# A transformer block on one core: tiling changes priced double in the planned order, narrow diagonal work of two head pairs in shared banks, four exp buffers

## The chip, the cores and the metric

One core of a Trainium2 chip runs the kernel. Its engines are TensorE (PE: matmuls, with PEld for its weight loads), VectorE (DVE), ScalarE (ACT), GpSimd (POOL) and SyncE (SP, which issues the DMAs). The metric is the device time of one launch in microseconds; lower is better.

## What is computed

A "macaron" block over x of 4 sequences x 2048 tokens x 256 channels, all in float32:

```python
x = x + 0.5 * ffn(layernorm(x))          # 256 -> 1024 -> 256, exact GELU
x = x + attention(layernorm(x))          # 16 heads of 16, causal, softmax
x = x + 0.5 * ffn(layernorm(x))          # the same FFN weights

# attention
kqv = x @ W_attn + b_attn                # k, q, v: 16 heads x 16
att = softmax(where(causal, q @ k.T / 4, -inf))
y = (att @ v) @ W_proj + b_proj
```

## The kernel before

**Tiling.** The 8192 tokens are 16 blocks of 512 (four to a sequence). Attention of a block goes in four steps, one for each group of four heads, so there are 64 steps `s`. Step `s` works on block `n = s // 4`, which is block `qb = n % 4` of its sequence, and reads keys of `4 * (qb + 1)` tiles of 128. The four heads of a group are two head pairs `p`. The two heads of a pair lie in rows 0 to 63 and 64 to 127 of TensorE's array and run beside each other ("rows" tiling, `u` is the head).

**What a step does.** First a row maximum: for each 128 queries `i`, each chunk of 512 keys `c` and each pair `p`, an item `M` computes scores of both heads into two neighbouring PSUM banks (L898), adds a causal mask with four small matmuls in the diagonal chunk (L905), and VectorE reduces them to maxima (L717). A step later the scores are made again, transposed: an item `S` for each key tile `kt` and pair `p` (L920) fills two banks, ScalarE takes the exp with the maximum already folded in (L793, into `pw`), GpSimd zeroes the triangle of the diagonal tiles (L620), and an item `PV` for each `kt` multiplies by v for all four heads into a bank of its own (L936), each head in 32 columns of the array ("PV" tiling). In the diagonal block the widths are 512, 384, 256 and 128 columns. A head's part of an item fills at most one bank. There are 1280 items `M`, 1280 `S` and 640 `PV`.

**The FFN and the projections** run in halves of 256 tokens with the whole array ("all" tiling). Each factor is split into a high and a low part of float32r, and a product is three matmuls (L809). Up projection `U` (four a half, two of 128 hidden channels each), GELU on ScalarE (`gel`, four slots), the cast to the high part on VectorE (`C`, L683), the low part on GpSimd (L614), down projection `D` (four a half, one bank that is held from the first to the last). `gh` and `gl` hold the eight hidden tiles of a half: the cast of pair `i` waits for down projection `i - 4` (L681). Transposes are L805.

**Banks.** Seven PSUM banks form a ring that all items but `PV` share. `M`, `S` and `O` need two neighbouring ones, the others one. Before an item TensorE waits until the earlier users of its banks have been drained (`wait_drained`).

**Exp buffers.** `pw` has `PSLOTS = 3` slots of two heads x 512. The exp of score item `i` waits for the `PV` that reads item `i - 3` (L792).

**The order.** `plan` writes each engine's order of items before the kernel is built. It simulates all engines with costs for each item. At each free moment of an engine it takes, among the items whose inputs are ready and whose banks are free, the one with the earliest due time (L339). Due times are laid out along the 64 steps (`STEP_COST`). Two of its rules matter here: a change of tiling costs TensorE `SWITCH` (L356), and ScalarE doesn't go back to exps before all four GELU items of a half are done (L332), as each function needs its table loaded. `COST` and `AFTER` hold the durations and the latency until others may go on.

## Time and profile before

| | us |
|---|---|
| median of three runs | 3003.08 |
| lowest, highest | 2994.63, 3006.07 |
| the profiled execution | 2998.2 |
| its span, first to last instruction | 2996.5 |

The page of the profile gives busy time by engine, the span in 40 slices, the chain that ended last, and the costliest groups of instructions. The mean granted clock of TensorE is 0.967 of full speed. A matmul's duration in a row is its latency; matmuls overlap, so what they cost is read from the distance of their starts.

### The profile page before, as it was taken

The numbers are of one execution on the slowest core, as the hardware profiler recorded it, in microseconds if no ns is written. First come the engines' busy times: TensorE is split into PE (matmuls) and PEld (weight loads), VectorE is DVE, ScalarE is ACT, GpSimd is POOL, SyncE is SP. The second block draws the span as 40 slices with busy tenths as digits, with TensorE's granted clock in tenths as the row PEclk, the third lists the DMA queues.
The fourth block names the chain that finished last, engine by engine and source line by source line (L and its number), as shares of the span: only waits on it lengthen the run. The fifth ranks groups of instructions, "written<-read, shape, count | busy, mean of one in ns | idle before, by whom it ended". The sixth has DMA issues, their size and how long they took to land.

```text
span 2996.5 us, 53527 instructions
## 1 busy us (share of the span) xinstructions
PE 2657.7 (89%) x20416; PEld 1616.9 (54%) x20416; DVE 1892.2 (63%) x2540; ACT 1636.3 (55%) x2232; POOL 1000.5 (33%) x1265
## 2 busy tenths in 40 slices
PE   4999998888999998988899999988889999998886
PEld 4656555544576655544466565554446665554344
DVE  5566766775366676776446667676635767667641
ACT  1345555555645556556654556556565455655564
POOL 6424332231354324133144524232216442332013
PEclk9889999999999999999999999999999999999998
DMA  2211101000111011000011111010101111001000
GB/s 69 45 34 23 37 12 23 26 12 12 37 27 44 17 33 23 19 19 12 12 48 31 29 23 30 20 26 12 23 14 35 48 23 37 12 12 30 12 8 8
DMA packets 57092, 76.19 MB, mean 25 GB/s; under 512 B 11664, under 2 KB 31760, under 8 KB 56848
## 3 DMA queue, kind: packets, MB, share of 16 engines
q1 hardware_dynamic: 56848, 72.78, 10.1%
q8 instruction: 172, 2.82, 0.4%
q14 instruction: 72, 0.59, 0.1%
HBM read 11.93 MB, written 8.39 MB: 7 GB/s over the span
## 4 chain that ended last, share of the span: by engine, by line
PE 76%; ACT 9%; DVE 8%; issue 4%; POOL 1%; DMA 0%; SPq 0%; ACTq 0%; POOLq 0%; DVEq 0%
PE ring L809 33%; PE pvb L936 17%; PE ring L920 11%; PE ring L898 10%; ACT pw L793 7%; DVE part L717 6%; PE ring L805 3%; PE ring L905 2%; ACT gel L785 1%; ACT L793 1%; POOL xn L600 1%; DVE gh L683 1%; DVE xs L691 0%; DMA b2b<-in_L_ffn_b 0%; DVE dnl L708 0%
## 5 line engine op out<-in xcount | busy, mean ns | idle before, releaser
L717 DVE TENSOR_REDUCE part<-ring 128x2 f32<-128x1024 f32 (+3 forms) x1280 | 1331.7, 1062 | 578.4 <-PE ring L905 302.0
L793 ACT ACTIVATE pw<-ring 128x1024 f32<-128x1024 f32 (+3 forms) x1280 | 1120.7, 896 | 875.4 <-PE ring L920 784.9
L620 POOL TENSOR_SCALAR_AFFINE_SELECT pw<-pw 128x256 f32<-128x256 f32 x512 | 208.1, 410 | 1514.1 <-ACT pw L793 1511.9
L920 PE MATMUL ring<-qring,kbuf 64*128 64x512 f32 (+3 forms) x2560 | 560.5, 436 | 130.4 <-ACT pw L793 69.1
L898 PE MATMUL ring<-kbuf,qring 64*128 64x512 f32 (+3 forms) x2560 | 566.6, 438 | 115.7 <-ACT pw L793 62.7
L936 PE MATMUL pvb<-pw,vall 128*17 128x512 f32 (+3 forms) x5120 | 610.3, 549 | 23.1 <-ACT pw L793 18.4
L898 PEld LDWEIGHTS ring<-kbuf,qring 64*128 64x128 f32 x2560 | 259.3, 190 | 458.1 <-issue 155.0
L920 PEld LDWEIGHTS ring<-qring,kbuf 64*128 64x128 f32 x2560 | 251.2, 187 | 445.7 <-ACT pw L793 184.9
L614 POOL TENSOR_TENSOR gl<-gel,gh 128x512 fp32r<-128x512 f32 x256 | 336.9, 1327 | 138.0 <-DVE gh L683 138.0
L809 PE MATMUL ring<-w2h,gh 128*128 128x256 f32 x1024 | 313.3, 306 | 1.1 <-issue 0.6
L809 PE MATMUL ring<-xfh,w1h 128*128 128x256 f32 x1024 | 296.0, 289 | 7.6 <-DVE xfl L675 5.9
L683 DVE CAST gh<-gel 128x512 fp32r<-128x512 f32 x256 | 173.6, 680 | 197.2 <-ACT gel L785 196.5
L785 ACT ACTIVATE gel<-ring,b1c 128x256 f32<-128x256 f32 x512 | 213.8, 471 | 149.2 <-PE ring L809 148.6
L809 PE MATMUL ring<-xfl,w1h 128*128 128x256 f32 x1024 | 289.6, 283 | 0.0
L809 PE MATMUL ring<-xfh,w1l 128*128 128x256 f32 x1024 | 289.0, 282 | 0.0
L809 PE MATMUL ring<-w2l,gh 128*128 128x256 f32 x1024 | 288.7, 282 | 0.0
L809 PE MATMUL ring<-w2h,gl 128*128 128x256 f32 x1024 | 287.7, 281 | 0.0
L600 POOL TENSOR_SCALAR xn<-xs,mv,rstd 128x256 f32<-128x256 f32 x192 | 239.4, 1251 | 9.6 <-PE ring L805 3.5
L809 PEld LDWEIGHTS ring<-w2h,gh 128*128 128x128 f32 x1024 | 193.7, 189 | 69.3 <-issue 60.6
L809 PEld LDWEIGHTS ring<-xfh,w1h 128*128 128x128 f32 x1024 | 196.1, 191 | 20.1 <-DVE xfl L675 9.0
L809 PEld LDWEIGHTS ring<-xfl,w1h 128*128 128x128 f32 x1024 | 196.3, 192 | 0.0
L809 PEld LDWEIGHTS ring<-xfh,w1l 128*128 128x128 f32 x1024 | 196.1, 191 | 0.0
(86 smaller groups left out, 2547.9 us busy)
## 6 DMA issues: line engine op xcount, KB each, us to landing
kbuf<-dnh SPq DMA_DIRECT2D x128, 128.0 KB
qring<-dnh SPq DMA_DIRECT2D x128, 128.0 KB
xs<-in_L_attn_x SPq DMA_DIRECT2D x16, 512.0 KB, 3.9
kbuf<-dnl SPq DMA_DIRECT2D x64, 128.0 KB
qring<-dnl SPq DMA_DIRECT2D x64, 128.0 KB
out<-xs SPq DMA_DIRECT2D x16, 512.0 KB, 2.9
vall<-in_L_ffn_w SPq DMA_DIRECT2D x2, 1024.0 KB, 6.6
qring<-mhl SPq DMA_DIRECT2D x128, 8.0 KB
```

What stands on the lines that cost most here:

```text
L600: nc.gpsimd.tensor_scalar(xn[:, o, t, :], xs[:, n % XS, 2 * hb + t, :], mv[:, o, t, 0:1], rstd[:, o, t:t + 1], ALU.subtract, ALU.mult).the ...
L614: nc.gpsimd.tensor_tensor(gl[:, js, :], gel[:, i % GSLOTS, :, :], f32(gh[:, js, :]), ALU.subtract).then_inc(s_gl, 1)
L620: nc.gpsimd.affine_select(out=tri, in_=tri, compare_op=ALU.is_ge, fill=0.0, base=0, pattern=[[0, 2], [1, P]], channel_multiplier=-1).then_ ...
L683: nc.vector.tensor_copy(gh[:, js, :], gel[:, i % GSLOTS, :, :]).then_inc(s_gh, 1)
L717: nc.vector.tensor_reduce(row, two(kind, x_)[:, :, 0:w], axis=AX.X, op=ALU.max).then_inc(s_max, 1)
L785: nc.scalar.activation(gel[:, i % GSLOTS, e, :], one(kind, x_)[:, e * HB:(e + 1) * HB], ACT.Gelu, bias=b1c[:, j:j + 1]).then_inc(s_gelu, 1)
L793: nc.scalar.activation(pw[:, i % PSLOTS, :, 0:w], two(kind, x_)[:, :, 0:w], ACT.Exp, scale=SCALE).then_inc(s_exp, 1)
L805: return nc.tensor.matmul(out_ap, in_ap, ident[:, :], start=True, stop=True, is_transpose=True)
L809: last = nc.tensor.matmul(out_ap, a, c, start=start and n == 0, stop=stop and n == 2)
L898: last = nc.tensor.matmul(pair[:, u, 0:w], qring[rows, s % QSLOTS, p, i * P:(i + 1) * P], kbuf[rows, PAIRS * g + p, c * BLK:c * BLK + w], ...
L920: last = nc.tensor.matmul(pair[:, u, 0:w], kbuf[rows, PAIRS * g + p, kt * P:(kt + 1) * P], qring[rows, s % QSLOTS, p, BLK - w:BLK], start= ...
L936: last = nc.tensor.matmul(pvb[32 * h:32 * h + VW, BLK - w:BLK], vall[:, kt, HG * g + h, :], pw[:, i % PSLOTS, h % 2, 0:w], start=kt == 0, ...
```

## The change

Six edits.

- `PSLOTS` goes from 3 to 4.
- To make room, `gh` and `gl` become rings of `HSLOTS = 3` pairs of hidden tiles in place of four; the cast waits for down projection `i - 3`.
- Where both head pairs fit side by side into the banks (width up to 256), one item `BOTH` takes the place of the items of pairs 0 and 1: for `M` at `i` = 0 and 1 of the diagonal chunk, for `S` at the last two key tiles. Head `u` still has bank `u`; the pairs lie behind each other in it. One reduce, one exp, one mask do for both.
- The items `M` of a step are ordered by `i`, `c`, `p`, no longer `i`, `p`, `c`.
- In the planner, a change of tiling costs 0.19 in place of 0.095, an item of another tiling than the standing one is ranked 1 us later than it is due (`STAY`), and TensorE's start after idling costs 0.05 more (`STALL`).
- Costs in `COST` and `AFTER` are set anew, most of TensorE's slightly lower.

```diff
-PSLOTS = 3
+PSLOTS = 4
 QSLOTS = 3
 GSLOTS = 4
+HSLOTS = 3
+BOTH = 2
...
-M_OF = [[(s, p, i, c) for i in range(TPB) for p in range(PAIRS) for c in range(step_of(s)[2] + 1)] for s in range(NS)]
+
+
+def maxes_of(s):
+
+    at = [(i, c) for i in range(TPB) for c in range(step_of(s)[2] + 1)]
+    return [(s, p, i, c) for i, c in at for p in ((BOTH,) if 2 * max_width(s, i, c) <= BLK else range(PAIRS))]
+
+
+def pairs_at(s, kt):
+    return (BOTH,) if 2 * score_width(s, kt) <= BLK else range(PAIRS)
+
+
+M_OF = [maxes_of(s) for s in range(NS)]
 MAXES = [m for ms in M_OF for m in ms]
-SCORES = [(s, kt, p) for s in range(NS) for kt in range(kts_of(s)) for p in range(PAIRS)]
+SCORES = [(s, kt, p) for s in range(NS) for kt in range(kts_of(s)) for p in pairs_at(s, kt)]
...
 COST = {
-    "PE": dict(T=0.45, U=1.45, D=1.45, V=1.42, QK=1.4, MT=0.12, YT=0.45, YC=0.45, O=1.42),
+    "PE": dict(T=0.435, U=1.4, D=1.41, V=1.4, QK=1.39, MT=0.11, YT=0.435, YC=0.435, O=1.4),
     "ACT": dict(T=0.64, QK=0.73, MT=0.31, YC=0.64, YS=0.64, U=0.99),
-    "DVE": dict(LN=1.39, T=0.73, C=0.51, R=0.73, V=0.73, QK=0.79, N=0.29, MT=0.32, YT=0.84, YC=0.73, O=1.27),
+    "DVE": dict(LN=1.39, T=0.73, C=0.7, R=0.73, V=0.73, QK=0.79, N=0.29, MT=0.32, YT=0.84, YC=0.73, O=1.27),
...
-AFTER = {"PE": 0.31, "ACT": 0.12, "DVE": 0.12, "POOL": 0.15, "SP": 2.2}
+AFTER = {"PE": 0.25, "ACT": 0.12, "DVE": 0.12, "POOL": 0.15, "SP": 2.2}
...
-SWITCH, TABLE = 0.095, 1.28
+SWITCH, STALL, TABLE = 0.19, 0.05, 1.28
+STAY = 1.0
 STEP_COST = (22.0, 29.5, 37.5, 45.5)
+
+
+def tiles_of(kind):
+
+    return kind if kind == "PV" else "rows" if kind in ("S", "M") else "all"
...
-            return due[x[0]] + (due[x[0] + 1] - due[x[0]]) * (x[1] + x[2] / 2) / kts_of(x[0])
+            return due[x[0]] + (due[x[0] + 1] - due[x[0]]) * (x[1] + x[2] % 2 / 2) / kts_of(x[0])
...
-            return score_width(*x[:2]) * 0.000427 + 0.02 if engine == "PE" else score_width(*x[:2]) * 0.001667 + 0.21
+            both = 2 if x[2] == BOTH else 1
+            w = score_width(*x[:2]) * both
+            return w * 0.000427 + 0.013 * both if engine == "PE" else w * 0.001667 + 0.21
...
-            masked = 0.15 if x[3] == step_of(x[0])[2] else 0.0
-            return w * 0.000427 + 0.02 + masked if engine == "PE" else w * 0.00208 + 0.195
-        return score_width(*x) * 0.001668 + 0.02
+            both = 2 if x[1] == BOTH else 1
+            w = max_width(x[0], *x[2:]) * both
+            masked = 0.1 * both if x[3] == step_of(x[0])[2] else 0.0
+            return w * 0.000427 + 0.013 * both + masked if engine == "PE" else w * 0.00208 + 0.195
+        return score_width(*x) * 0.001668
...
             elif kind == "C":
                 yield "ACT", "U", x
-                if HALF_NO[x[:3]]:
-                    yield "PE", "D", (*HALVES[HALF_NO[x[:3]] - 1], x[3])
+                if UP_NO[x] >= HSLOTS:
+                    yield "PE", "D", UPS[UP_NO[x] - HSLOTS]
...
-                if engine == "PE" and kind == "U" and items[at][3]:
-                    when -= 1000
+                if engine == "PE":
+                    when += STAY * (tiles_of(kind) != mode) - 1000 * (kind == "U" and items[at][3] > 0)
                 ready.append((when, kind, items[at], takes))
...
             if engine == "PE":
-                tiles = kind if kind == "PV" else "rows" if kind in ("S", "M") else "all"
-                takes += SWITCH if tiles != mode else 0.0
-                mode = tiles
+                takes += SWITCH if tiles_of(kind) != mode else STALL if now > free_at["PE"] + 0.02 else 0.0
+                mode = tiles_of(kind)
...
-        gh, gl = sb("gh", [P, FT, HB], F32R), sb("gl", [P, FT, HB], F32R)
+        gh, gl = sb("gh", [P, HSLOTS, 2, HB], F32R), sb("gl", [P, HSLOTS, 2, HB], F32R)
...
-                    tri = pw[:, i % PSLOTS, :, 0:P]
+                    tri, heads = pw[:, i % PSLOTS, :, 0:P], [[0, 2]]
+                    if x_[2] == BOTH:
+                        w = score_width(*x_[:2])
+                        tri = pw[:, i % PSLOTS, :, 0:2 * w].rearrange("p u (q w) -> p u q w", q=2)[:, :, :, 0:P]
+                        heads = [[0, 2], [0, 2]]
                     nc.gpsimd.affine_select(out=tri, in_=tri, compare_op=ALU.is_ge, fill=0.0, base=0,
-                                            pattern=[[0, 2], [1, P]], channel_multiplier=-1).then_inc(s_mask, 1)
+                                            pattern=[*heads, [1, P]], channel_multiplier=-1).then_inc(s_mask, 1)
...
-                    if i >= FT // 2:
-                        dve.wait_ge(s_down, i - FT // 2 + 1)
-                    nc.vector.tensor_copy(gh[:, js, :], gel[:, i % GSLOTS, :, :]).then_inc(s_gh, 1)
+                    if i >= HSLOTS:
+                        dve.wait_ge(s_down, i - HSLOTS + 1)
+                    nc.vector.tensor_copy(gh[:, i % HSLOTS, :, :], gel[:, i % GSLOTS, :, :]).then_inc(s_gh, 1)
...
-                    row = part[:, s % 2, 4 * p + i:16:8, c]
+                    row, scores = part[:, s % 2, 4 * p + i:16:8, c], two(kind, x_)[:, :, 0:w]
+                    if p == BOTH:
+                        row = part[:, s % 2, i:16:4, c].rearrange("p (u q) -> p u q", q=2)
+                        scores = two(kind, x_)[:, :, 0:2 * w].rearrange("p u (q w) -> p u q w", q=2)
                     dve.wait_ge(s_mf, M_NO[x_] + 1)
-                    nc.vector.tensor_reduce(row, two(kind, x_)[:, :, 0:w], axis=AX.X, op=ALU.max).then_inc(s_max, 1)
+                    nc.vector.tensor_reduce(row, scores, axis=AX.X, op=ALU.max).then_inc(s_max, 1)
...
-                    w = score_width(*x_[:2])
+                    w = score_width(*x_[:2]) * (2 if x_[2] == BOTH else 1)
...
-                    for u in range(2):
-                        rows = slice(KR * u, KR * (u + 1))
-                        last = nc.tensor.matmul(pair[:, u, 0:w], kbuf[rows, PAIRS * g + p, kt * P:(kt + 1) * P],
-                                                qring[rows, s % QSLOTS, p, BLK - w:BLK], start=True, stop=True)
+                    for a, q in enumerate(range(PAIRS) if p == BOTH else (p,)):
+                        for u in range(2):
+                            rows = slice(KR * u, KR * (u + 1))
+                            last = nc.tensor.matmul(pair[:, u, a * w:(a + 1) * w],
+                                                    kbuf[rows, PAIRS * g + q, kt * P:(kt + 1) * P],
+                                                    qring[rows, s % QSLOTS, q, BLK - w:BLK], start=True, stop=True)
```

## Rows read from the trace of the kernel before

**Rows 1.** The page, busy us of each engine, share of the span, instructions.
```profile
PE 2657.7 (89%) x20416; PEld 1616.9 (54%) x20416; DVE 1892.2 (63%) x2540; ACT 1636.3 (55%) x2232; POOL 1000.5 (33%) x1265
```

**Rows 2.** The page, chain of work that ended last, shares of the span.
```profile
PE 76%; ACT 9%; DVE 8%; issue 4%; POOL 1%; DMA 0%; SPq 0%; ACTq 0%; POOLq 0%; DVEq 0%
```

**Rows 3.** TensorE's waits: who waited for whom, total us, times, longest.
```profile
PE ring L920 <- ACT pw L793: 69.1, 119, 1.0
PE ring L898 <- ACT pw L793: 62.7, 102, 1.4
PE ring L920 <- DVE part L717: 54.5, 79, 1.0
PE ring L898 <- DVE part L717: 44.1, 81, 1.2
...
PE pvb L936 <- ACT pw L793: 18.4, 37, 0.7
...
PE pvb L936 <- POOL pw L620: 2.6, 3, 1.1
```

**Rows 4.** Timeline of TensorE from 2305 us: start, duration, line, tile, count.
```profile
2305.28 0.28 PE L809 MATMUL ring<-w2l,gh 128*128 128x256 f32 x1
2305.40 0.28 PE L809 MATMUL ring<-w2h,gl 128*128 128x256 f32 x1
2305.61 1.05 PE L936 MATMUL pvb<-pw,vall 128*17 128x512 f32 x8
2306.59 0.33 PE L898 MATMUL ring<-kbuf,qring 64*128 64x128 f32 x2
...
2308.50 0.28 PE L809 MATMUL ring<-w2l,gh 128*128 128x256 f32 x1
2308.62 0.28 PE L809 MATMUL ring<-w2h,gl 128*128 128x256 f32 x1
2308.83 0.39 PE L920 MATMUL ring<-qring,kbuf 64*128 64x256 f32 x2
```

**Rows 5.** TensorE's narrow score groups: busy us, mean ns, idle before, releasers.
```profile
L898 PE MATMUL ring<-kbuf,qring 64*128 64x256 f32 x256 | 49.2, 370 | 18.0 <-ACT pw L793 9.5 <-DVE part L717 8.3
L920 PE MATMUL ring<-qring,kbuf 64*128 64x256 f32 x256 | 47.9, 364 | 20.3 <-ACT pw L793 20.1
...
L920 PE MATMUL ring<-qring,kbuf 64*128 64x128 f32 x256 | 39.5, 298 | 9.6 <-ACT pw L793 8.6 <-DVE part L717 0.9
L898 PE MATMUL ring<-kbuf,qring 64*128 64x128 f32 x256 | 38.2, 293 | 11.6 <-ACT pw L793 8.9 <-DVE part L717 2.6
```

**Rows 6.** VectorE's maxima and the cast of GELU's output, groups by form.
```profile
L717 DVE TENSOR_REDUCE part<-ring 128x2 f32<-128x1024 f32 x896 | 1082.1, 1222 | 393.5 <-PE ring L898 268.6 <-PE ring L905 119.5
L683 DVE CAST gh<-gel 128x512 fp32r<-128x512 f32 x256 | 173.6, 680 | 197.2 <-ACT gel L785 196.5
...
L717 DVE TENSOR_REDUCE part<-ring 128x2 f32<-128x512 f32 x128 | 87.9, 688 | 56.6 <-PE ring L905 55.7
L717 DVE TENSOR_REDUCE part<-ring 128x2 f32<-128x256 f32 x128 | 53.7, 421 | 60.7 <-PE ring L905 59.7
```

**Rows 7.** ScalarE's exps, groups by form.
```profile
L793 ACT ACTIVATE pw<-ring 128x1024 f32<-128x1024 f32 x896 | 902.0, 1024 | 614.3 <-PE ring L920 590.4 <-PE pvb L936 22.3
...
L793 ACT ACTIVATE pw<-ring 128x768 f32<-128x768 f32 x128 | 103.9, 812 | 104.5 <-PE ring L920 66.5 <-PE pvb L936 37.6
L793 ACT ACTIVATE pw<-ring 128x512 f32<-128x512 f32 x128 | 76.3, 596 | 110.0 <-PE ring L920 89.7 <-PE pvb L936 20.3
...
L793 ACT ACTIVATE pw<-ring 128x256 f32<-128x256 f32 x128 | 48.9, 382 | 46.5 <-PE ring L920 38.3 <-PE pvb L936 7.2
```

**Rows 8.** GpSimd's selects: the triangle mask, and one of 128 elements.
```profile
L620 POOL TENSOR_SCALAR_AFFINE_SELECT pw<-pw 128x256 f32<-128x256 f32 x512 | 208.1, 410 | 1514.1 <-ACT pw L793 1511.9
...
L564 POOL TENSOR_SCALAR_AFFINE_SELECT ident<-ident 128x128 f32<-128x128 f32 x1 | 0.3, 297 | 0.2 <-POOL minus_half L562 0.2
```

More of the change, by code:

```diff
@@ L91 @@
 M_AT = {m: (i, len(ms)) for ms in M_OF for i, m in enumerate(ms)}
-LAST_S = [S_NO[s, kts_of(s) - 1, PAIRS - 1] for s in range(NS)]
+LAST_S = [S_NO[s, kts_of(s) - 1, BOTH] for s in range(NS)]
 LAST_PV = [PV_NO[s, kts_of(s) - 1] for s in range(NS)]
@@ L212, in awaited @@
             elif kind == "PV":
-                for p in range(PAIRS):
+                for p in pairs_at(*x):
                     yield "ACT", "S", (*x, p)
@@ L812, in wait_drained @@
             def wait_drained(kind, x_):
-                for old, y in BEFORE[kind, x_]:
+                for old, y in dict.fromkeys(BEFORE[kind, x_]):
                     if old == "S":
```

47 lines of the change are left out of this document (26 added, 21 removed).

## The prediction

> **What bounds the kernel now.** I read the page's busy shares first [rows 1]: TensorE is busy for 2657.7 us of 2996.5, and no other engine passes 63%. The chain of work that ended last [rows 2] agrees: it runs on TensorE for 76% of the span. So the question is how TensorE's time is made up. The profiled execution took 2998.2 us (its span and 1.7 us around it), 4.9 us under the median of 3003.08. I sum against 2998.2 and don't correct for that.
>
> Three things in TensorE's time are not arithmetic.
>
> First, waits. TensorE's idle time is 2996.5 - 2657.7 = 339 us. About 37 us of it is the start. The waits by releaser [rows 3] say what most of the rest is: 69.1 + 62.7 us for exps of ScalarE and 54.5 + 44.1 us for maxima of VectorE, all ahead of score matmuls. These are waits for a pair of ring banks to be emptied: 230 us in 381 waits, 0.6 us each. A further 18.4 us stands ahead of PV, for the exp itself.
>
> Second, changes of tiling, which stand inside the busy time. The timeline [rows 4] has FFN products 0.12 us apart (2305.28 to 2305.40). From the last product to the PV behind it is 0.21 us (2305.40 to 2305.61), and from the last product to a score matmul 0.21 us (2308.62 to 2308.83). A change costs 0.09 us. From the trace's order of all 20416 matmuls I count 2214 changes; the order that the old planner writes has 2215. At 0.09 us that is about 200 us, 6.6% of the span. Nearly every one of the 640 PV items stands alone between two changes.
>
> Third, narrow score work. The forms of 128 and 256 columns have the idle time before them that their rows give [rows 5]: 18.0 + 20.3 + 9.6 + 11.6 = 59.5 us. They are a fifth of all score items (512 of 2560) and have a quarter of the ring waits.
>
> **Fewer changes of tiling.** Preference and doubled price only reorder. How many changes go can't be read from a trace, so I bound it from the old order. In the old planner's list, 318 of the 2215 changes were made while an item of the standing tiling was ready, had its banks, and was due less than 1 us later. These are the ones that a preference of 1 us turns at first sight. Putting such an item first saves two changes if it stood alone (90 of them) and none at once if it led a longer run (228 of them), though then its followers often come along. So 90 x 2 = 180 changes is the low end, 318 x 2 = 636 the high end. I take 300, as PV can't often be paired: the second PV needs an exp that was only just started, and 639 runs of PV for 640 items show how rarely one is ready. 300 x 0.09 = 27 us (16 to 57). That time lies on TensorE and so on the path. The doubled price itself adds no instruction. It makes the planner believe that TensorE is later than it is, and the lowered item costs (1.45 to 1.40 us for FFN items, 0.31 to 0.25 us behind an item) do the opposite. I take 0 for the two, with 15 us to both sides, a twentieth of the 339 us of idle.
>
> **Narrow work of both pairs in one item.** Each of the 64 steps has four maximum items and four score items of 128 or 256 columns, two head pairs at each of two places. The two head pairs of a place become one item, so 128 maximum and 128 score items go, and with them as many bank pairs. Matmul count and columns stay. VectorE [rows 6]: 128 x 0.688 + 128 x 0.421 = 142 us becomes 64 x 1.222 + 64 x 0.688 = 122 us, 20 us less. ScalarE [rows 7]: 128 x 0.596 + 128 x 0.382 = 125 us becomes 64 x 1.024 + 64 x 0.596 = 104 us, 21 us less. Both lie beside TensorE; what reaches the path is the ring. Half of the narrow waits, 30 us, is the most natural measure; a merged item holds its banks longer than one narrow one did, so I take 22 us (5 to 45). GpSimd's mask [rows 8] takes 0.410 us for 256 elements and 0.297 us for 128, so an estimate for 512 is 0.41 + 2 x 0.113 = 0.64 us. 256 x 0.41 = 105 us becomes 128 x 0.64 = 82 us, on an engine 33% busy. The mask of a merged item ends 0.23 us later in itself; that is covered by the score and maximum work between exp and PV, for TensorE waited for a mask 2.6 us in all [rows 3]. Without this cover it would be 128 x 0.23 = 29 us.
>
> **Fourth exp buffer.** With three buffers an exp has to wait until the PV three scores back has run. ScalarE's idle time ahead of exps that PV ended is 22.3 + 37.6 + 20.3 + 7.2 = 87 us [rows 7]. A late exp costs TensorE something only when the bank pair or the exp is what it waits for next, and that is 69.1 + 62.7 + 18.4 = 150 us [rows 3]. Most of the 87 us should go. I let a third of them, 30 us, reach TensorE (0 to 87). What is late next is ScalarE itself in the stretches in which GELU holds its table (line 332 keeps exps away until a half's four are done).
>
> **Three slots for the split GELU.** This pays for the buffer: the cast of the fourth pair of a half now waits for the first down projection of the same half, on VectorE's queue, and behind it stand maxima. Of the 197.2 us idle ahead of the cast, 196.5 us was GELU's [rows 6], so the old limit of four never bit. A limit of three can bite once per half, 64 times. The planner knows of it and puts other work ahead. Bounds: 0 and 64 x 0.68 us (one cast's length) = 44 us. I take 5 us lost. The new order of maximum items (chunk before pair) changes no count and I give it nothing.
>
> **Sum.** 2998.2 - 27 - 22 - 30 + 5 = 2924 us, a gain of 2.5%.
>
> **Rivals.** (1) The ring of banks is the bound, not TensorE's stream. Then each change saved turns into a longer wait for VectorE or ScalarE, and only what makes the draining shorter counts: 20 us of VectorE or 21 us of ScalarE, and some of the buffer's 30. For it: 230 us of ring waits, spread over the whole run. Against it: these waits are 8% of the span, both draining engines are idle over a third of the time, and there are long runs of FFN work that wait for nothing. Time: 2998 - 20 - 10 = about 2968 us.
> The Trainium skill has a rule for this side. "TensorEngine Tiling (Array Packing)", PSUM Bottleneck: tiling makes TensorE faster but not the emptying of PSUM, which may then become the limit. In the same direction "Perfetto Trace Analysis", Identifying the Most-Contended Engine, calls the matmul busy share a bad measure of headroom and wants the weight loads' share, here 54% [rows 1], under VectorE's 63%. Read by these, changes saved would be worth nothing. The chain's 76% on TensorE speaks against reading it so.
>
> (2) It hardly does what it says: PV stays alone, the merged runs are split elsewhere, and the third GELU slot eats the buffer's gain. Changes fall by 100 (9 us), 10 us of merging, 0 of the buffer, 10 us lost to GELU: about 2989 us.
>
> (3) Slower: staying costs more than it saves. Longer runs of score items fill three bank pairs in a row with nothing between to let them drain. One more ring wait costs 0.6 us, and one change saved only 0.09 us, so a stay must miss a full ring six times in seven to pay. If n of the some 300 stays end in a wait, the loss is 0.6 n; it eats the whole 74 us from n = 123 on. At 200 it gives 2924 + 120 = 3044 us. Against it: the planner stays only where its own clock has a free pair, and its order's counted changes match the trace. For it: that clock charges 0.19 us for a change that takes 0.09, so ring banks that it holds for free are often not yet.
>
> **How the numbers follow.** The forecast, 2870 to 2965 us, gets 0.59; more gain than that (terms at their high ends: 57 + 45 + 87 = 189 us) 0.05. Rival 1, around 2968, gets 0.18, rival 2 0.08, rival 3 0.10. The range: the low end takes in most of the high ends of two terms, 2998 - 57 - 45 - 40 = 2856. The high end takes in rivals 1 and most of 2, up to 2990; rival 3 and the deepest gains are left out. A measurement of this kernel can tell about 0.5%, 15 us, from no change. Faster by more (under 2988): 0.59 + 0.05 + 0.18 = 0.82, within 0.5%: rival 2's 0.08 and 0.01 of rival 3, together 0.09; slower: the other 0.09 of rival 3.
>
> **What would show it.** In the changed kernel's trace: some 1900 changes of tiling (1600 to 2050). Exps and maxima 1152 each, 960 of them over 1024 elements; masks 384. VectorE's and ScalarE's busy time 20 us lower each. ScalarE's idle time that PV ends, 87 us, under 40. TensorE's waits on ScalarE's exps under 110 us, on maxima about 85. If changes fall by hundreds while TensorE's idle time grows by as much, rival 1 holds; if it grows by more and rows-to-rows waits multiply, rival 3. If the cast shows idle time that the down projection ended of over 20 us, I undersized the GELU slots. The prediction would be most wrong if the new planner's order differs in a way that has nothing to do with the terms, as a greedy order can.

## The result, and the profile after

The changed kernel takes 2796.23 us (2794.09 to 2797.89), the kernel before 3001.1 us over its runs of the same comparison. The ratio is 0.9318, 95% interval 0.9298 to 0.9338: 205 us or 6.8% less. Forecast were 2924 us, with 2856 us as the low end. The sign was right and the size was far off.

The page of the changed kernel: busy us by engine, the granted clock in 40 slices, and the chain that ended last.

```profile
span 2794.3 us, 50746 instructions
PE 2553.0 (91%) x20416; PEld 1568.5 (56%) x20416; DVE 1851.9 (66%) x2412; ACT 1614.5 (58%) x2104; POOL 982.3 (35%) x1137
...
PEclk9889999999999999999999999999999999999998
...
PE 76%; ACT 9%; DVE 8%; issue 4%; POOL 2%; DMA 1%; SPq 0%; ACTq 0%; POOLq 0%; DVEq 0%
```

TensorE is idle for 2794.3 - 2553.0 = 241 us, where it was 339 [rows 1]: 98 us less. The other 105 us come out of its busy time, with the very same 20416 matmuls. Part of that is the clock. The page's row of it has the very same digits before and after, so it doesn't show the difference; the view by core gives the mean granted clock of each span:

```profile
core 0: 2996.5 us, clock 0.967
```
```profile
core 0: 2794.3 us, clock 0.980
```

The clock has two levels, 2.4 GHz and 1.2 GHz. By the clock's records in the trace, 199 us of the span before lie at the lower one (the mean of 0.967 says the same: 3.3% x 2 of the span), and 109 us of the span after. FFN products follow each other at 0.117 us at the upper level and at 0.213 us at the lower (medians, the kernel before), so somewhat less than half of the time there is lost: 90 us less at the lower level give back up to 90 / 2 = 45 us. The executions of one kernel give a smaller price. The kernel before ran 38 times beside the others, its spans 2988 to 3010 us at mean clocks of 0.969 to 0.959. A straight line through them has 0.33 us more for each us more at the lower level, with the order of work unchanged. By that, 90 us are worth 30 us. The prediction had no such term.

TensorE's waits of the changed kernel, as in [rows 3]: who waited for whom, us in total, times, longest.

```profile
PE ring L953 <- ACT pw L821: 46.9, 72, 0.9
PE ring L929 <- ACT pw L821: 45.5, 85, 1.1
...
PE ring L929 <- DVE part L745: 29.4, 68, 1.3
PE ring L953 <- DVE part L745: 27.8, 58, 1.1
PE pvb L973 <- ACT pw L821: 6.5, 14, 0.7
PE pvb L973 <- POOL pw L646: 4.4, 13, 0.8
```

Ring waits fell from 230 to 150 us, on VectorE (99 to 57) somewhat more than on ScalarE (132 to 92). Groups by form of the changed kernel: TensorE's narrow items as in [rows 5] (busy, mean ns, idle before), then VectorE as in [rows 6], ScalarE as in [rows 7] and GpSimd as in [rows 8].

```profile
L929 PE MATMUL ring<-kbuf,qring 64*128 64x256 f32 x256 | 42.7, 360 | 6.2 <-ACT pw L821 3.4 <-DVE part L745 2.8
...
L929 PE MATMUL ring<-kbuf,qring 64*128 64x128 f32 x256 | 34.0, 292 | 2.5 <-ACT gel L813 0.9 <-DVE part L745 0.8 <-ACT pw L821 0.3
L953 PE MATMUL ring<-qring,kbuf 64*128 64x256 f32 x256 | 31.6, 324 | 2.6 <-ACT pw L821 2.4
...
L953 PE MATMUL ring<-qring,kbuf 64*128 64x128 f32 x256 | 26.0, 281 | 1.9 <-DVE part L745 1.9
```
```profile
L708 DVE CAST gh<-gel 128x512 fp32r<-128x512 f32 x256 | 151.6, 593 | 257.3 <-ACT gel L813 176.1 <-PE ring L837 80.7
...
L745 DVE TENSOR_REDUCE part<-ring 128x4 f32<-128x1024 f32 x64 | 78.2, 1221 | 39.9 <-PE ring L937 39.9
...
L745 DVE TENSOR_REDUCE part<-ring 128x4 f32<-128x512 f32 x64 | 44.1, 690 | 42.3 <-PE ring L937 41.6
```
```profile
L821 ACT ACTIVATE pw<-ring 128x1024 f32<-128x1024 f32 x960 | 956.6, 1028 | 609.8 <-PE ring L953 605.1 <-PE pvb L973 1.3
...
L821 ACT ACTIVATE pw<-ring 128x768 f32<-128x768 f32 x128 | 103.0, 815 | 70.5 <-PE ring L953 69.6
...
L821 ACT ACTIVATE pw<-ring 128x512 f32<-128x512 f32 x64 | 38.2, 597 | 65.7 <-PE ring L953 65.7
```
```profile
L646 POOL TENSOR_SCALAR_AFFINE_SELECT pw<-pw 128x256 f32<-128x256 f32 x256 | 105.2, 412 | 604.9 <-ACT pw L821 603.8
...
L646 POOL TENSOR_SCALAR_AFFINE_SELECT pw<-pw 128x512 f32<-128x512 f32 x128 | 81.5, 640 | 194.2 <-ACT pw L821 194.1
```

The single prices came true: merged reduces at 1.221 and 0.690 us, the wide mask at 0.640 us, ScalarE's waits for PV from 87 us to 1.3 us in the row that still names any, narrow waits from 59.5 to 13.2 us. The changes of tiling, counted in the order of the trace, are 2004 in place of 2214. One row is new: the cast now waits 80.7 us for a down projection (L837). I had priced that as a small loss.

**A seventh edit.** The whole diff holds one line more than the six edits of the section on the change, and the prediction has no term for it. Before an item, TensorE waits for each of its banks. Where one earlier item held both banks of a pair, the kernel before waits for the same thing twice, and the changed kernel once:

```diff
-                for old, y in BEFORE[kind, x_]:
+                for old, y in dict.fromkeys(BEFORE[kind, x_]):
```

TensorE's queue then has 1109 waiting instructions of 0.05 us in place of 3378. The timelines show a maximum that frees a bank pair, and the matmul that waited for it: first the kernel before, then the changed one.

```profile
1134.78 1.23 DVE L717 TENSOR_REDUCE part<-ring 128x2 f32<-128x1024 f32 x1 [0.70 <-PE ring L898]
1136.15 0.50 PE L898 MATMUL ring<-kbuf,qring 64*128 64x512 f32 x2 [1.18 <-DVE part L717]
```
```profile
1293.06 1.23 DVE L745 TENSOR_REDUCE part<-ring 128x2 f32<-128x1024 f32 x1 [0.53 <-PE ring L929]
1294.34 0.50 PE L929 MATMUL ring<-kbuf,qring 64*128 64x512 f32 x2 [1.09 <-DVE part L745]
```

The matmul starts 0.14 us behind the maximum's end before, and 0.05 us behind it after. Over all ring waits the medians are 0.145 us (381 waits) and 0.053 us (283 waits). So each ring wait is 0.09 us shorter, 25 us for the 283 that are left and 34 us for the old 381. No kernel has this edit alone, so what it is worth in the end is an estimate from these lengths.

### The profile page after: what moved, and what is told of

Its sections match the earlier page's. It is cut to its first block, busy times and chain, and to the rows that moved or that the text cites. A ratio compares the mean times of both kernels' runs of the same rounds, so it can differ in the third digit from the quotient of the medians.

```text
span 2794.3 us, 50746 instructions
## 1 busy us (share of the span) xinstructions
PE 2553.0 (91%) x20416; PEld 1568.5 (56%) x20416; DVE 1851.9 (66%) x2412; ACT 1614.5 (58%) x2104; POOL 982.3 (35%) x1137
## 4 chain that ended last, share of the span: by engine, by line
PE 76%; ACT 9%; DVE 8%; issue 4%; POOL 2%; DMA 1%; SPq 0%; ACTq 0%; POOLq 0%; DVEq 0%
PE ring L837 35%; PE pvb L973 16%; PE ring L953 10%; PE ring L929 10%; ACT pw L821 7%; DVE part L745 6%; PE ring L833 3%; PE ring L937 2%; POOL xn L622 1%; ACT L821 1%; POOL pw L646 1%; DMA xs<-in_L_attn_x 1%; DVE xs L777 0%; DVE xs L716 0%; ACT gel L813 0%
## 5 line engine op out<-in xcount | busy, mean ns | idle before, releaser
L745 DVE TENSOR_REDUCE part<-ring 128x2 f32<-128x1024 f32 (+3 forms) x1152 | 1309.7, 1163 | 413.8 <-PE ring L937 208.8
L821 ACT ACTIVATE pw<-ring 128x1024 f32<-128x1024 f32 (+2 forms) x1152 | 1094.5, 980 | 746.0 <-PE ring L953 740.4
L929 PE MATMUL ring<-kbuf,qring 64*128 64x512 f32 (+3 forms) x2560 | 538.4, 429 | 79.9 <-ACT pw L821 45.5
L973 PE MATMUL pvb<-pw,vall 128*17 128x512 f32 (+3 forms) x5120 | 596.7, 539 | 13.9 <-ACT pw L821 6.5
L953 PE MATMUL ring<-qring,kbuf 64*128 64x512 f32 (+3 forms) x2560 | 515.2, 425 | 80.4 <-ACT pw L821 46.9
L646 POOL TENSOR_SCALAR_AFFINE_SELECT pw<-pw 128x256 f32<-128x256 f32 (+1 forms) x384 | 186.7, 488 | 799.1 <-ACT pw L821 797.9
L929 PEld LDWEIGHTS ring<-kbuf,qring 64*128 64x128 f32 x2560 | 244.7, 189 | 341.2 <-ACT pw L821 120.5
L953 PEld LDWEIGHTS ring<-qring,kbuf 64*128 64x128 f32 x2560 | 229.7, 186 | 367.7 <-ACT pw L821 133.7
L708 DVE CAST gh<-gel 128x512 fp32r<-128x512 f32 x256 | 151.6, 593 | 257.3 <-ACT gel L813 176.1
L837 PE MATMUL ring<-w2h,gh 128*128 128x256 f32 x1024 | 311.2, 304 | 1.8 <-DVE xs L716 1.8
L837 PE MATMUL ring<-xfh,w1h 128*128 128x256 f32 x1024 | 296.7, 290 | 6.2 <-DVE xfl L701 6.1
L837 PE MATMUL ring<-xfl,w1h 128*128 128x256 f32 x1024 | 290.1, 283 | 0.0
L837 PE MATMUL ring<-xfh,w1l 128*128 128x256 f32 x1024 | 289.5, 283 | 0.0
L837 PE MATMUL ring<-w2l,gh 128*128 128x256 f32 x1024 | 288.3, 282 | 0.0
L837 PE MATMUL ring<-w2h,gl 128*128 128x256 f32 x1024 | 287.7, 281 | 0.0
L837 PEld LDWEIGHTS ring<-w2h,gh 128*128 128x128 f32 x1024 | 193.0, 189 | 91.1 <-issue 77.6
L837 PEld LDWEIGHTS ring<-xfh,w1h 128*128 128x128 f32 x1024 | 196.6, 192 | 23.7 <-issue 9.4
L837 PEld LDWEIGHTS ring<-xfl,w1h 128*128 128x128 f32 x1024 | 196.7, 192 | 0.0
L837 PEld LDWEIGHTS ring<-xfh,w1l 128*128 128x128 f32 x1024 | 196.6, 192 | 0.0
```

The costliest lines, as they stand in the source:

```text
L646: nc.gpsimd.affine_select(out=tri, in_=tri, compare_op=ALU.is_ge, fill=0.0, base=0, pattern=[*heads, [1, P]], channel_multiplier=-1).then_ ...
L708: nc.vector.tensor_copy(gh[:, i % HSLOTS, :, :], gel[:, i % GSLOTS, :, :]).then_inc(s_gh, 1)
L745: nc.vector.tensor_reduce(row, scores, axis=AX.X, op=ALU.max).then_inc(s_max, 1)
L821: nc.scalar.activation(pw[:, i % PSLOTS, :, 0:w], two(kind, x_)[:, :, 0:w], ACT.Exp, scale=SCALE).then_inc(s_exp, 1)
L837: last = nc.tensor.matmul(out_ap, a, c, start=start and n == 0, stop=stop and n == 2)
L929: last = nc.tensor.matmul(pair[:, u, a * w:(a + 1) * w], qring[rows, s % QSLOTS, q, i * P:(i + 1) * P], kbuf[rows, PAIRS * g + q, c * BLK: ...
```

## The experiments

Eighteen kernels ran, each timed against the kernel before. The table gives the median, the ratio with its interval, and three readings of each one's own profiled execution: TensorE's idle time (span less busy), its time at half clock, and the changes of tiling counted in the trace.

All of them were built from the changed kernel and so have the seventh edit, apart from the two nudges of the kernel before and the one without GELU table. In their traces the median from a bank pair's release to the matmul is 0.052 to 0.054 us, in those three and the kernel before 0.144 or 0.145 us. So every "alone" below is the part and the seventh edit together, and is too high by what that edit gives. Comparisons of two kernels that both have it are free of this.

| kernel | us | ratio (95%) | idle | half clock | changes |
|---|---|---|---|---|---|
| before | 3001 | 1 | 339 | 199 | 2214 |
| changed | 2796 | 0.932 (0.930 to 0.934) | 241 | 109 | 2004 |
| price and preference alone | 2960 | 0.985 (0.982 to 0.988) | 315 | 233 | 2045 |
| merging alone | 2840 | 0.946 (0.943 to 0.948) | 270 | 90 | 2163 |
| both buffer edits alone | 2884 | 0.960 (0.958 to 0.963) | 281 | 106 | 2187 |
| costs alone | 2961 | 0.986 (0.983 to 0.989) | 325 | 145 | 2171 |
| changed, without price | 2847 | 0.948 (0.947 to 0.950) | 270 | 117 | 2142 |
| changed, without merging | 2858 | 0.952 (0.951 to 0.953) | 280 | 123 | 2005 |
| changed, without buffers | 2816 | 0.938 (0.937 to 0.940) | 268 | 69 | 2006 |
| changed, without costs | 2780 | 0.926 (0.925 to 0.928) | 227 | 100 | 2015 |
| before, LEAD 15.1 | 2976 | 0.992 (0.990 to 0.994) | 336 | 175 | 2190 |
| before, LEAD 14.8 | 2992 | 0.998 (0.996 to 0.999) | 340 | 203 | 2213 |
| changed, LEAD 15.1 | 2789 | 0.930 (0.928 to 0.932) | 237 | 115 | 2008 |
| order of maxima alone | 2962 | 0.988 (0.986 to 0.990) | 319 | 182 | 2176 |
| no GELU table | 2978 | 0.993 (0.991 to 0.996) | 337 | 189 | 2214 |
| merging alone, drained in two | 2850 | 0.950 (0.948 to 0.953) | 269 | 121 | 2163 |
| three GELU slots alone | 2936 | 0.979 (0.976 to 0.981) | 314 | 103 | 2212 |
| the same, four exp buffers at run time | 2902 | 0.968 (0.966 to 0.970) | 292 | 100 | 2212 |
| changed, STAY 4 | 2874 | 0.957 (0.955 to 0.960) | 304 | 188 | 1696 |
| changed, STAY 2, old costs | 2785 | 0.928 (0.926 to 0.930) | 245 | 116 | 1842 |

### One part alone, added to the kernel before

Price and preference:

```diff
-SWITCH, TABLE = 0.095, 1.28
+SWITCH, STALL, TABLE = 0.19, 0.05, 1.28
+STAY = 1.0
```

> The kernel before, with the preference to stay (1 us), the doubled price of a change and the price of a start after idling alone; its order has 2045 changes of tiling in place of 2214. Theory 1 (the saving of 202 us sits in fewer waits, from merged items and the fourth buffer; a change is worth 0.09 us): 169 changes x 0.09 = 15 us, so about 2985 us. Theory 2 (the planned price of a change is what spreads the work so that banks are drained in time, and each change costs more than its 0.09 us, since it also exposes a weight load): 60 us or more, 2940 us or less, with TensorE's idle time down by over 30 us.

2960 us, 44 us less. Idle time fell by 24 us, below theory 2's mark of 30, and half-clock time even rose by 34 us. Neither theory holds as it stands: more than changes at 0.09 us explain (15 us), less than theory 2 asked. With the seventh edit in it, and a scatter of orders as below, the 29 us above those 15 can't be put down to the price.

Merging:

```diff
+    return [(s, p, i, c) for i, c in at for p in ((BOTH,) if 2 * max_width(s, i, c) <= BLK else range(PAIRS))]
+    return (BOTH,) if 2 * score_width(s, kt) <= BLK else range(PAIRS)
```

> The kernel before, with narrow diagonal items of both head pairs merged alone (256 items fewer; 2163 changes). Theory 1: half of the 59.5 us of waits ahead of narrow items, 256 item starts at about 0.1 us and 51 changes at 0.09 us: 60 us, about 2940 us. Theory 2: the banks saved aren't the limit and 20 us at most goes, 2980 us.

2840 us: 163 us less, nearly three times the larger expectation. Idle time is 69 us less, half-clock time 109 us less. This kernel has the new order of maxima too. The kernel with that order alone (below, 2962 us) has the seventh edit as well, so it is the fair partner: against it merging takes 122 us. TensorE's wide items in the kernel with the order alone, and then with merging:

```profile
L929 PE MATMUL ring<-kbuf,qring 64*128 64x512 f32 x1792 | 419.2, 468 | 73.2 <-ACT pw L821 38.2 <-DVE part L745 25.5 <-DVE xfl L701 3.7
L953 PE MATMUL ring<-qring,kbuf 64*128 64x512 f32 x1792 | 417.8, 471 | 90.0 <-DVE part L745 52.2 <-ACT pw L821 32.1 <-DVE xs L777 2.6
```
```profile
L953 PE MATMUL ring<-qring,kbuf 64*128 64x512 f32 x1792 | 412.8, 464 | 82.7 <-DVE part L745 54.5 <-ACT pw L821 25.7 <-DVE xs L777 0.7
L929 PE MATMUL ring<-kbuf,qring 64*128 64x512 f32 x1792 | 407.9, 460 | 60.0 <-ACT pw L821 38.9 <-DVE part L745 18.9 <-DVE xfl L701 0.5
```

Their waits fell from 163 to 143 us, and those ahead of the narrow items from 46 to 11 us.

Buffers:

```diff
-PSLOTS = 3
+PSLOTS = 4
+HSLOTS = 3
```

> The kernel before, with four exp buffers and three slots for the split GELU alone (2187 changes). Theory 1: ScalarE's 87 us of waiting for PV nearly vanish, and a half of it reaches TensorE: 40 to 50 us, about 2955 us. Theory 2: exps are seldom what TensorE lacks; under 15 us, 2988 us or more.

2884 us: 120 us less, more than twice the larger expectation. Idle time 58 us, half-clock time 92 us less.

Costs:

```diff
-AFTER = {"PE": 0.31, "ACT": 0.12, "DVE": 0.12, "POOL": 0.15, "SP": 2.2}
+AFTER = {"PE": 0.25, "ACT": 0.12, "DVE": 0.12, "POOL": 0.15, "SP": 2.2}
...
```

> The kernel before, with the planner's item costs set anew alone (2171 changes). Theory 1: no work is removed, so within 15 us of the kernel before: 2990 to 3010 us. Theory 2 (the order's clock was wrong, and items were planned at times at which their banks are not free): 40 us or more goes, 2960 us or less, all of it TensorE's idle time.

2961 us, 43 us less, of which 14 us is idle time and up to 27 us the clock. Theory 2's place (all of it idle time) is wrong. Here no work was to be removed, and yet the seventh edit did remove waits, so these 43 us don't show what the costs do.

The four add up to 370 us, where together they give 205. The seventh edit is counted in all four.

### One part taken out of the changed kernel

> The changed kernel without the preference to stay, and with the old price of a change (0.095 us, none for a start after idling); 2142 changes in place of 2004. If a change is worth 0.09 us: 138 x 0.09 = 12 us longer, about 2808 us. If the price is what makes the order good: 60 us or more longer, 2856 us or more.

2847 us, 50 us longer with 138 changes more. That is 38 us over what the changes alone cost; 29 us of it is idle time.

> The changed kernel with the narrow items of the two head pairs apart again (2005 changes, 256 items more). If merging takes waits and item starts away: 60 us longer, about 2856 us. If its part is small: 20 us at most, 2816 us.

2858 us, 62 us longer, as the first case says.

> The changed kernel with three exp buffers and four slots for the split GELU (2006 changes). If the fourth buffer takes waits away: 40 to 50 us longer, about 2840 us, with ScalarE's waits for PV back at some 80 us. If exps are seldom what TensorE lacks: under 15 us, 2811 us or less.

2816 us, 20 us longer: between the cases. Idle time is 26 us more, and half-clock time 40 us less.

> The changed kernel with the old item costs in the planner (2015 changes). If the costs carry nothing: within 15 us, 2781 to 2811 us. If the order's clock mattered: 40 us or more longer, 2836 us or more, as idle time of TensorE.

2780 us, 16 us shorter. In the changed kernel the new costs carry nothing, or harm slightly; 16 us is within what a nudged order moves. It is faster than both kernels of this case (0.926).

All of these have the seventh edit. Taken out singly, the four are worth 50 + 62 + 20 - 16 = 116 us. These are the better measures of the forecast's terms.

### How much is luck of a greedy order

Four kernels change no work. Three are nudges of one due time, to 15.1 and to 14.8 in the kernel before and to 15.1 in the changed one:

```diff
-LEAD = 15.0
+LEAD = 15.1
```

> The kernel before with LEAD 15.1 in place of 15.0, so that due times of maxima move by 0.1 us and nothing else: 792 of 4096 items of TensorE's order stand elsewhere, 2190 changes. Theory 1 (the parts act by what they do to banks, exps and clock): within 15 us of the kernel before, 2986 to 3016 us. Theory 3 (the order before was an unlucky one of a greedy planner, and nearly any new order is better): 40 us or more less, 2960 us or under, with less half-clock time.

> The kernel before with LEAD 14.8 in place of 15.0: a second nudge of the order alone (2213 changes). The first gave 23 us less. If the old order was an unlucky one: again 15 to 60 us less. If orders scatter to both sides: anything within 30 us of 3000.

> The changed kernel with LEAD 15.1 in place of 15.0 (2008 changes): how far luck of the order moves the changed kernel. Expected within 25 us of 2796; if it is 60 us or more longer, much of the whole gain was luck.

2976 us (23 us less, in half-clock time 23 us less), 2992 us (9 us less) and 2789 us (7 us less than the changed kernel). So these three orders scatter by 7 to 23 us, all to the fast side, and the old one wasn't some 60 us unlucky. What a part does below 25 us can't be told from luck. The fourth is the order of maximum items:

```diff
-[(s, p, i, c) for i in range(TPB) for p in range(PAIRS) for c in range(step_of(s)[2] + 1)]
+[(s, p, i, c) for i in range(TPB) for c in range(step_of(s)[2] + 1) for p in range(PAIRS)]
```

> The kernel before, with the maximum items of a step in the order place, chunk, pair in place of place, pair, chunk (2176 changes); nothing merged. If the 163 us of the merged items come from the new order of maxima: most of them here, 2870 us or less. If they come from the merging: within 20 us of the kernel before. Theory 3: 40 us less or more.

2962 us, 37 us less: more than my 20 us for "merging alone does it", far less than "most of it". Of the 163 us of merging, 37 to 41 us are the order of maxima and the seventh edit, which this kernel can't part, and 122 us are the merging with the order it allows.

### What merging pays with

In the kernel with merging alone, in its very order and banks, exp and reduce of a merged item are made in two instructions:

```diff
-                    nc.scalar.activation(pw[:, i % PSLOTS, :, 0:w], two(kind, x_)[:, :, 0:w],
-                                         ACT.Exp, scale=SCALE).then_inc(s_exp, 1)
+                    h = w // 2 if x_[2] == BOTH else w
+                    for a in range(0, w, h):
+                        done = nc.scalar.activation(pw[:, i % PSLOTS, :, a:a + h], two(kind, x_)[:, :, a:a + h],
+                                                    ACT.Exp, scale=SCALE)
+                    done.then_inc(s_exp, 1)
```

> The kernel with merged items alone (2840 us), in its very order and banks, with each merged item's exp and reduce made in two instructions, one for each head pair: ScalarE and VectorE get their 21 and 20 us of busy time back. If merging pays by shorter draining: most of the gain goes, 2900 us or more. If it pays by fewer items on TensorE and the order they allow: within 20 us of 2840.

2850 us: 10 us longer, with idle time unchanged at 269 us. Only half of the busy time came back, though: 9.5 us on ScalarE and 8.2 us on VectorE, where 21 and 20 were expected. So shorter draining is a small part of merging's 122 us, and its full price is not shown.

The trace also gives the time that score items hold their pair (start of the item to end of its exp, summed). It fell from 2286 us to 2069 us with merging alone and to 2040 us with the buffers alone, 2008 us in the changed kernel. For maximum items it hardly moved (2329, 2303, 2342, 2272 us). It is tempting to take this for the cause, but this run speaks against it. Drained in two, score items hold their pairs for 2244 us again and maximum items for 2491 us, with 10 us lost. The kernel with the price alone holds them for 2513 us and is faster than the kernel before. What stays in both merged kernels is the number: 256 items fewer ask for a bank pair and start on TensorE. That this is what pays is argued, not shown by a run of its own.

### Where the clock falls

In the kernel before, 23 of 54 halves of the FFN away from start and end have the clock fall 6 to 11 us after the half's first GELU. TensorE is idle there, from 5 to 10 us after that GELU, for 1.24 us on average. First I took ScalarE's table loads for the cause (the FFN's function is the exponential here, so the output differs):

```diff
-                                             ACT.Gelu, bias=b1c[:, j:j + 1]).then_inc(s_gelu, 1)
+                                             ACT.Exp, bias=b1c[:, j:j + 1]).then_inc(s_gelu, 1)
```

> The kernel before in its very order, with the exponential in place of GELU in the FFN, so that ScalarE never loads another table: 119 loads of 1.28 us go (the output is not the reference's). If TensorE's clock falls because TensorE stands still behind each burst of GELU (8 us after its start in the kernel before): the waits in that place go, half-clock time falls from 200 us to some 60 us (that of the start), and the time by 100 us or more, under 2900 us. If the clock falls for another reason: the half-clock time stays near 200 us, and the time falls by the waits alone, some 40 us.

2978 us, 20 us less. The loads are gone (ScalarE's busy time fell by 150 us) and the idle time stood: 337 us in all, 1.25 us behind a burst. Half-clock time is still 189 us, so this theory fell as I had put it. In that place 15 halves have a fall in place of 23, for about the same idle time: what is idle there doesn't by itself decide whether the clock falls. The order, planned with the loads, still has the same items behind each other; TensorE waits for other things.

The three GELU slots alone, which I had expected to lose:

```diff
-                    if i >= FT // 2:
-                        dve.wait_ge(s_down, i - FT // 2 + 1)
+                    if i >= HSLOTS:
+                        dve.wait_ge(s_down, i - HSLOTS + 1)
```

> The kernel before with three slots for the split GELU in place of four and nothing else (2212 changes). It can only lose or be moved by another order: within 25 us of the kernel before, the size by which a nudged order moved it. If it is far below, the buffers' 120 us have to do with this part or with luck.

2936 us, 65 us less, with idle time down by 25 us and half-clock time from 199 to 103 us. Its profiled execution is the fastest of its four, 2926 us at a mean clock of 0.982; the others took 2934 to 2938 us at 0.976 to 0.978, so the table's half-clock time flatters it. Part of the 65 us is the seventh edit. Against the three kernels that also have it and differ from the kernel before in the order alone (2960 to 2962 us), 25 us are left. The cast of a half's fourth pair used to start 6.2 us after the half's first GELU, in just that stretch; now it waits for the down projection and starts 21.0 us after it (means over all halves). The same half in both kernels; of the 54 it is the one with the most idle time in that stretch, 2.59 us, so it shows the effect at its largest. First the kernel before: the timelines of GpSimd, VectorE and TensorE (start, duration, line, tile, count, idle before) behind a burst of GELU that starts at 2205.9 us.

```profile
2210.57 2.75 POOL L614 TENSOR_TENSOR gl<-gel,gh 128x512 fp32r<-128x512 f32 x2 [0.36 <-DVE gh L683]
2213.27 0.41 POOL L620 TENSOR_SCALAR_AFFINE_SELECT pw<-pw 128x256 f32<-128x256 f32 x1
...
2209.14 1.82 DVE L683 CAST gh<-gel 128x512 fp32r<-128x512 f32 x2 [0.30 <-ACT gel L785]
2212.90 0.69 DVE L717 TENSOR_REDUCE part<-ring 128x2 f32<-128x512 f32 x1 [1.93 <-PE ring L905]
...
2213.26 0.98 PE L920 MATMUL ring<-qring,kbuf 64*128 64x512 f32 x4 [0.40 <-ACT pw L793]
2214.17 0.63 PE L936 MATMUL pvb<-pw,vall 128*17 128x128 f32 x8
```

Two low parts stand on GpSimd for 2.75 us, and the triangle mask starts when they are about done, at 2213.27. With three slots, where the burst starts at 2148.6 us:

```profile
2153.31 1.27 POOL L635 TENSOR_TENSOR gl<-gel,gh 128x512 fp32r<-128x512 f32 x1 [0.36 <-DVE gh L707]
2155.19 0.41 POOL L645 TENSOR_SCALAR_AFFINE_SELECT pw<-pw 128x256 f32<-128x256 f32 x1 [0.61 <-ACT pw L820]
...
2155.39 0.28 PE L936 MATMUL ring<-behind,sel 64*128 64x128 bf16 x4
2155.74 0.41 PE L972 MATMUL pvb<-pw,vall 128*17 128x128 f32 x8
```

One low part, then the mask as soon as its exp is done. The mask starts 6.6 us after the burst's start in place of 7.4, and its PV 7.1 us in place of 8.3 (the new order also has that PV ahead of two score items). The view of stretches for this half in the kernel before, with three slots, and in the changed kernel (us, busy us and instructions of PE, PEld, DVE, ACT, POOL, then the granted clock):

```profile
2205.90:2211.00 5.10, 5.06 (x47) 4.07 (x45) 3.29 (x4) 3.81 (x9) 3.01 (x3) 1.00 0.00 0
2211.00:2215.00 4.00, 2.05 (x18) 0.94 (x18) 0.69 (x1) 2.24 (x4) 2.67 (x3) 0.89 0.00 0
2215.00:2221.00 6.00, 5.34 (x24) 1.52 (x24) 0.68 (x2) 4.23 (x5) 0.00 (x0) 0.50 0.01 3
```
```profile
2148.60:2153.70 5.10, 5.10 (x47) 4.27 (x46) 2.66 (x3) 3.64 (x10) 2.96 (x3) 1.00 0.01 3
2153.70:2157.70 4.00, 2.52 (x24) 1.25 (x22) 0.78 (x2) 3.81 (x6) 1.29 (x2) 1.00 0.00 0
2157.70:2163.70 6.00, 4.97 (x38) 1.33 (x38) 1.56 (x3) 4.82 (x6) 0.00 (x0) 1.00 0.00 0
```
```profile
2064.10:2069.20 5.10, 5.10 (x58) 4.05 (x58) 2.15 (x3) 4.05 (x10) 3.32 (x3) 1.00 0.01 3
2069.20:2073.20 4.00, 2.95 (x26) 1.16 (x24) 1.64 (x3) 3.99 (x6) 0.63 (x1) 1.00 0.00 0
2073.20:2079.20 6.00, 5.88 (x44) 2.52 (x40) 0.96 (x1) 4.79 (x6) 0.00 (x0) 1.00 0.00 0
```

Of the 4 us in the middle TensorE is busy for 2.05 us, and the clock falls to its lower level at 2214.1, for 6.8 us. With three slots it is busy for 2.52 us, in the changed kernel for 2.95 us, and the clock stays. Over all 54 halves, 6 falls remain in place of 23, both with three slots alone and in the changed kernel; the idle time there is 1.02 us and 0.92 us a half. The half-clock time of the whole kernel fell by 95 us, which at 0.33 us each is 31 us, and the idle time in that place by 54 x 0.22 = 12 us. That the waits bring the falls is argued from this. No run took them away in a fixed order: three slots came with another order, and with the seventh edit.

### What the fourth exp buffer pays with

The kernel with three GELU slots alone, in its very order; `plan` still counts three exp buffers, four are there at run time:

```diff
-PSLOTS = 3
+PSLOTS = 4
...
-            elif kind == "S" and S_NO[x] >= PSLOTS:
-                yield "PE", "PV", SCORES[S_NO[x] - PSLOTS][:2]
+            elif kind == "S" and S_NO[x] >= PSLOTS - 1:
+                yield "PE", "PV", SCORES[S_NO[x] - PSLOTS + 1][:2]
```

> The kernel with three GELU slots alone, in its very order and banks, but with four exp buffers at run time: the plan is made for three. If the fourth buffer pays by sparing ScalarE its waits for PV as they stand in the old order (87 us of ScalarE's idle time): 30 to 60 us less than with three. If it pays by the order that the plan can write when exps may run ahead: under 15 us less, and the 120 us are the order's.

2902 us, 34 us less than 2936. The profiled executions differ by 28 us, of which 22 us is idle time and next to nothing the clock. ScalarE's waits for PV went, as this row shows against the 37.6 us of its like in [rows 7] (37.3 us with three GELU slots alone):

```profile
L820 ACT ACTIVATE pw<-ring 128x768 f32<-128x768 f32 x128 | 103.3, 815 | 63.5 <-PE ring L952 62.7
```

The order planned for four gives a further 18 us (2884), within the scatter. The fourth buffer beside four GELU slots wasn't tried. So the 120 us of both buffer edits are 65 of the GELU slots with the seventh edit, 34 of the fourth buffer at run time, and 18 of order or luck. Taken out of the changed kernel, both together are worth 20 us.

### How far the preference to stay goes

```diff
-STAY = 1.0
+STAY = 4.0
```

> The changed kernel with a preference to stay of 4 us in place of 1 (1696 changes in place of 2004). A change is worth 0.09 us: 308 x 0.09 = 28 us less, 2768 us. Rival (longer runs of score items meet full banks): TensorE's idle time grows by more than 28 us, and the kernel takes 2800 us or more.

2874 us, 78 us longer, though 308 changes more are gone: the rival holds. Idle time is 62 us more and half-clock time 78 us more (up to 39 us); less 28 us of changes, that makes 73 of the 78. The ring waits, against those of the changed kernel above:

```profile
PE ring L929 <- ACT pw L821: 69.8, 137, 1.0
PE ring L953 <- ACT pw L821: 56.0, 90, 1.1
PE ring L953 <- DVE part L745: 46.9, 85, 1.3
...
PE ring L929 <- DVE part L745: 32.6, 68, 1.3
```

205 us in 380 waits in place of 150 us in 283.

> The changed kernel with a preference of 2 us and the old item costs, which gave 16 us alone (1842 changes). If both add: 2796 - 16 - 15 = 2765 us. If the 16 us were luck of one order: about 2780 us, with a scatter of 10 us.

2785 us. The two do not add; it equals the version without the new costs (2780 us) within the scatter.

## Why the prediction was wrong

**The account.** Over these kernels, three readings of a trace explain most of a difference: idle time, half of the half-clock time, and 0.09 us a change. For the changed kernel: 98 + 45 + 210 x 0.09 = 162 of the 202 us between the spans. In the kernels with the seventh edit, what that gives is inside the idle time. Three GELU slots alone: 25 + 48 + 0 = 73 of 73. Four buffers in the same order: 47 + 49 + 0 = 96 of 100. Merging alone: 69 + 54 + 5 = 128 of 155. The rest of merging, 27 us over 256 items fewer, is 0.11 us for each item's start, which stood in no term of mine. In the changed kernel 40 us are left so. The price edit alone leaves a like rest (46 us of span, of which 24 - 17 + 15 = 22 are explained), and there no item went.

Most of that rest comes out when all 20 traces are taken together. I estimate by a least-squares fit of TensorE's busy time to three numbers of each trace: its busy time at half clock, the changes of tiling, and whether the narrow items are merged. The fit gives 0.53 us for each us at half clock, 0.13 us a change (0.10 to 0.16) and 0.09 us an item (0.05 to 0.13); single kernels lie up to 13 us off it. For the changed kernel, busy for 180 us at half clock before and for 93 us after, that is 46 + 27 + 23 = 96 of the 105 us of busy time. Of the price edit's rest it leaves some 14 us open.

**Changes of tiling: size right.** Forecast 300 changes and 27 us, measured 210 and 19 us at 0.09 us each, 27 us at the 0.13 us of the fit, both inside 16 to 57. With the price edits taken out of the changed kernel 50 us are lost, though, 29 of them idle time: an order with a price on changes also makes other waits. "I take 0 for the two" (price and costs) was the loose end. For the costs it stands: 43 us better alone, the seventh edit included, and 16 us worse in company, so nothing that can be carried over.

**Merging: the step that failed in size.** "Half of the narrow waits, 30 us, is the most natural measure ... I take 22 us (5 to 45)". The narrow waits fell from 59.5 to 13.2 us, by 46 us and not by a half, and merging takes 62 us (out of the changed kernel) to 122 us (against the same order of maxima without it). I read what a merged item is worth off half of the waits in front of the narrow items. Against the kernel with the new order alone, the runs show four things in its place: 35 us fewer narrow waits, 20 us fewer waits ahead of wide items, the item starts on TensorE, and up to 46 us of clock. Shorter draining, which I had worked out with care, was a small part: half of it given back cost 10 us.

**Fourth buffer: right.** Forecast 30 us of 87, measured 34 us in a fixed order, without the other edits.

**GELU slots: probably the wrong sign.** "I take 5 us lost", with 0 and 44 us lost as bounds; measured 65 us gained with the seventh edit in it, some 25 us against kernels that have it too, which is as much as a nudge can move. A loss isn't seen. My sign for a slot count set too low was idle time ahead of the cast of over 20 us; it is 80.7 us, and those waits cost nothing that shows. I looked at who would wait for the cast and not at what stands behind it on VectorE and GpSimd in the place that it leaves: maxima, and the mask of a step's last tiles, in the stretch in which TensorE had least to do. The bound "nothing below zero" had no reason behind it. Whether the emptied place or the new order made the gain, no run parts.

**The clock: a term that was missing.** 30 to 45 us, a quarter to a third of what the forecast fell short by (128 us). The mean of 0.967 was there to read.

**The seventh edit: another.** The diff had the line, and I put it at nothing by not naming it. It takes 0.09 us from each ring wait, 25 to 34 us. "0.6 us each" for a ring wait had in it the time that the second wait for the same release took.

**Rivals.** Rival 1 (saved changes turn into longer waits for the ring) and rival 2 (hardly anything happens) fell: idle time fell by 98 us. Rival 3 is real, with its mechanism, but at a preference of 4 us: 97 ring waits more, 56 us in all, and the clock on top. At 1 us the point from which it decides isn't reached.

**What I said the trace would show.** Exps and maxima 1152 each, 384 masks, 20 us of busy time less on ScalarE: so it is; VectorE's fell by 40 us, as the casts got shorter too (680 to 593 ns). ScalarE's idle time that PV ends, under 40 us: 1.3. Waits on exps under 110 us: 99. On maxima about 85: 57. Some 1900 changes (1600 to 2050): 2004.

## What to carry to other kernels

Where a ring of buffers feeds the bound engine, price the items that go also by their own starts and by who else could use the slot, not by a share of the waits in front of them alone. The sum of the time that slots are held was no guide here. Read the whole diff for lines that look like tidying: a second wait for the same release cost 0.09 us at each of some 380 waits, and it spoilt every comparison of a part alone with the kernel before. Build the partner of a comparison from the same code. And before trusting a gain of one part of a planned order, nudge the order without changing work: here that alone moves 7 to 23 us.

## What was not expected of the hardware

TensorE's clock fell to 1.2 GHz behind 23 of 54 like places of the kernel before, and TensorE stood still for 1.38 us at most at once in the 10 us ahead of each. In the half shown above the longest wait ahead of the fall was this one; a second, of 0.40 us, ended at 2213.26, and the clock fell at 2214.1.

```profile
2212.35 0.39 PE L898 MATMUL ring<-kbuf,qring 64*128 64x256 f32 x2 [1.38 <-ACT pw L793]
```

The Trainium skill's page "TensorE: Matmul & The Clock Gate" tells under "HAM oscillation — how this bites in real kernels" of a clock that falls again and again within a kernel, behind DMA waits of 3 to 5 us. These traces agree that it recurs with the loop, and show it behind waits of 1.38 us and less.

A table load of 1.28 us, 119 times, 153 us of ScalarE in all, gave only 20 us when it was taken away in a fixed order.

A wait in TensorE's queue for something that had just been waited for was not free: with it the matmul started 0.145 us behind the release, without it 0.053 us.
